# Ten layer norms of a six-stage transformer block on eight cores: residual in the accumulator, epsilon in the aggregation, turns by a scaled identity

### What is the reference?

```python
x = x + xattn0(_layernorm(x), ctx, masks)     # A, B: top-32 attention, S4D convolution, two norms with gain, GELU MLP
x = x + attn0(_layernorm(x))                  # C: 16 heads, latent K and V
x = x + ffn0(_layernorm(x))                   # D: 8 routed experts and a shared one
x = x + xattn1(_layernorm(x), ctx, mask)      # E: 16 heads over 1601 context rows
x = x + attn1(_layernorm(x))                  # F: top-64 of 80 keys, heads mixed, bias bo
x = x + ffn1(_layernorm(x))                   # G: ReLU MLP, then (t - mean) * rsqrt(var + 1e-5) * gamma + beta

def _layernorm(x):  # no gain, eps 1e-5
    return (x - mean(x)) / sqrt(var(x) + eps)
```

### What does the change do?

The helper `layernorm` is split. Stages D to G no longer add the residual on VectorE: TensorE multiplies X by the identity into the bank that holds the block's output, statistics are read from PSUM, and ScalarE copies the sum to X (`residual_out`). Epsilon goes into `bn_aggr` as a third group of statistics, with count 0. The mean is subtracted while GpSimd takes the power; then a diagonal matrix `diag = ident * rstd` is made, and the turn is a product with it, in halves of 128 channels, each in a bank of its own, copied by ScalarE and VectorE. The first product of a stage waits for one half at a time. In B and G the second norm's output is added to X in the same instruction as the gain, with beta added to X beforehand. The fillers are placed anew: 7 to 4 in B's end, 4 more after C's first products, one less at C's end; one value moves from E's entry to its pieces.

```diff
-        def layernorm(dve, v, own, name, src, dst, ready=None, gain=None, signal=None):
-            n = LAYERNORMS.index(name) + 1
+        def stats(dve, v, own, name, src, ready=None):
             if ready is not None:
                 own.need(ready)
             own.step(v.bn_stats(bn[:, 0:6], src))
-            own.step(v.bn_aggr(bn[:, 6:8], bn[:, 0:6]))
-            v.tensor_scalar(bn[:, 8:9], bn[:, 7:8], EPS, None, ALU.add).then_inc(S["ln_var"], 1)
...
+            v.bn_aggr(bn[:, 9:11], bn[:, 0:9]).then_inc(S["ln_var"], 1)
+            dve.wait_ge(S["ln_var"], LAYERNORMS.index(name) + 1)
+        def root(dve, name):
+            dve.wait_ge(S["ln_rstd"], LAYERNORMS.index(name) + 1)
+        MEAN, VAR, RSTD = bn[:, 9:10], bn[:, 10:11], bn[:, 11:12]
+        def centred(v, name, src, gain=None):
+            dst = xn if gain is None else work
             if gain is None:
-                dve.wait_ge(S["ln_rstd"], n)
-                i_ = v.tensor_scalar(dst, src, bn[:, 6:7], bn[:, 9:10], ALU.subtract, ALU.mult)
+                i_ = v.tensor_scalar(dst, src, MEAN, None, ALU.subtract)
             else:
-                own.step(v.scalar_tensor_tensor(dst, src, bn[:, 6:7], gains[:, gain, :], ALU.subtract, ALU.mult))
-                dve.wait_ge(S["ln_rstd"], n)
-                i_ = v.scalar_tensor_tensor(dst, dst, bn[:, 9:10], gains[:, gain + 1, :], ALU.mult, ALU.add)
-            i_.then_inc(S[signal], 1)
+                i_ = v.scalar_tensor_tensor(dst, src, MEAN, gains[:, gain, :], ALU.subtract, ALU.mult)
+            i_.then_inc(S["xn"], 1)
+        def scales(dve, v, name):
+            root(dve, name)
+            v.tensor_scalar(diag, ident, RSTD, None, ALU.mult).then_inc(S["diag"], 1)
+        def second_half(dve, v, stage):
+            dve.wait_ge(S["x_tp"], halves_turned(stage, 1))
+            v.tensor_copy(xnT[:, 1, :], PS[:, TURN_BANK[stage][1], 0:P]).then_inc(S["xT1"], 1)
+        def first_half(act, stage):
+            act.wait_ge(S["x_tp"], halves_turned(stage, 0))
+            cp(xnT[:, 0, :], PS[:, TURN_BANK[stage][0], 0:P]).then_inc(S["xT0"], 1)
+        def residual_out(act, stage, bk):
+            act.wait_ge(S["xn"], XT.index(stage) + 2)
+            cp(X[:], PS[:, bk, 0:D]).then_inc(S["X_sb"], 1)
         MADE = {name: n for n, name in enumerate(("ones", "bias_ones", "A_half", "minus16", "ident16", "ones16", "film_rows"), 1)}
-        XN, XT = "ACDEFG", "ABCDEFG"
+        XT = "ABCDEFG"
+        TURN_BANK = {"B": (0, 6), "C": (0, 1), "D": (1, 2), "E": (0, 3), "F": (1, 2), "G": (6, 7)}
+        def halves_turned(stage, half):
+            return 2 * XT.index(stage) + half
         LAYERNORMS = ("A0", "B1", "B2", "B3", "C0", "D0", "E0", "F0", "G0", "G1")
         def rstd(pool, g, name):
             pool.wait_ge(S["ln_var"], LAYERNORMS.index(name) + 1)
-            g.tensor_tensor(bn[:, 9:10], bn[:, 8:9], mhalf[:], ALU.pow).then_inc(S["ln_rstd"], 1)
+            g.tensor_tensor(RSTD, VAR, mhalf[:], ALU.pow).then_inc(S["ln_rstd"], 1)
         def pe_turn(pe, bk, x):
             for c in range(2):
                 i_ = pe.transpose(PS[:, bk, c * P:(c + 1) * P], x[:, c * P:(c + 1) * P], ident)
             return i_
+        def pe_scaled_turn(pe, mm, stage, x, biased=False):
+            pe.wait_ge(S["xn"], XT.index(stage) + 1)
+            pe.wait_ge(S["diag"], XT.index(stage))
+            for c in range(2):
+                mm(PS[:, TURN_BANK[stage][c], 0:P], x[:, c * P:(c + 1) * P], diag, start=not biased, stop=True
+                   ).then_inc(S["x_tp"], 1)
...
         VALUE_STEPS = [(b, c) for b in range(B) for c in range(NJ)]
-        EARLY, IN_NORM, IN_QUERIES = 19, 22, 24
-        BEFORE_PIECE = (10, 13)
-        VALUE_BANK = [4 + n % 4 for n in range(IN_NORM)] + [6, 7, 6, 7]
+        EARLY, IN_NORM, IN_QUERIES = 19, 21, 23
+        BEFORE_PIECE = (7, 10, 13)
+        VALUE_BANK = [4 + n % 4 for n in range(IN_NORM)] + [6, 7, 6, 7, 6]
...
         def dve_A(dve, v, own):
+            v.memset(bn[:, 6:8], 0.0)
+            own.step(v.memset(bn[:, 8:9], EPS * D))
             dve.wait_ge(S["x_in"], 16)
-            layernorm(dve, v, own, "A0", X[:], xn, signal="xn")
+            stats(dve, v, own, "A0", X[:])
+            root(dve, "A0")
+            v.tensor_scalar(xn, X[:], MEAN, RSTD, ALU.subtract, ALU.mult).then_inc(S["xn"], 1)
...
             pe_key(pe, mm, 15)
             pe_key(pe, mm, 16)
-            pe.wait_ge(S["B_h"], 1)
-            pe_turn(pe, 0, work).then_inc(S["x_tp"], 1)
-            pe_fill(pe, mm, 1)
+            pe.wait_ge(S["gains_in"], 16 * 2)
+            for c in range(2):
+                mm(PS[:, TURN_BANK["B"][c], 0:P], gains[0:1, 3, c * P:(c + 1) * P], ones[0:1, :], start=True, stop=False)
+            pe_scaled_turn(pe, mm, "B", work, biased=True)
+            o = PS[:, 1, 0:D]
+            mm(o, ident, xn, start=True, stop=False)
             pe.wait_ge(S["wB2_in"], 16)
-            pe.wait_ge(S["xT"], XT.index("B") + 1)
             for c in range(8):
                 cs = slice(c * P, (c + 1) * P)
-                i_ = mm2(PS[:, 2 + c // 4, (c % 4) * P:(c % 4 + 1) * P],
-                         [wB2["w1"][:, k, cs] for k in range(2)], [xnT[:, k, :] for k in range(2)])
+                product = mm2 if c else partial(both_halves, pe, mm, "B")
+                i_ = product(PS[:, 2 + c // 4, (c % 4) * P:(c % 4 + 1) * P],
+                             [wB2["w1"][:, k, cs] for k in range(2)], [xnT[:, k, :] for k in range(2)])
                 if c % 4 == 3:
                     i_.then_inc(S["hid_psum"], 1)
-            o = PS[:, 1, 0:D]
-            mm(o, ones[0:1, :], row_of["b2_0"], start=True, stop=False)
+            mm(o, ones[0:1, :], row_of["b2_0"], start=False, stop=False)
             for c in range(8):
                 if c % 4 == 0:
                     pe.wait_ge(S["hid"], c // 4 + 1)
                 i_ = mm(o, hid[:, c, :], wB2["w2"][:, c, :], start=False, stop=c == 7)
             i_.then_inc(S["y_psum"], 1)
-            pe_fill(pe, mm, 6)
+            pe_fill(pe, mm, 4)
...
             own.step(v.tensor_tensor(xf, PS[:, 1, 0:D], film_scale, ALU.mult))
             own.need(m)
             m = own.mark(v.tensor_tensor(xn, xn, xf, ALU.add))
-            layernorm(dve, v, own, "B2", xn, work, m, gain=2, signal="B_h")
+            stats(dve, v, own, "B2", xn, m)
+            centred(v, "B2", xn, gain=2)
+            scales(dve, v, "B2")
+            second_half(dve, v, "B")
+            own.step(v.tensor_tensor(X[:], X[:], gains[:, 5, :], ALU.add))
+            y = PS[:, 1, 0:D]
             dve.wait_ge(S["y_psum"], XT.index("B"))
-            m = own.mark(v.tensor_tensor(xn, xn, PS[:, 1, 0:D], ALU.add))
-            layernorm(dve, v, own, "B3", xn, work, m, gain=4, signal="B_out")
+            stats(dve, v, own, "B3", y)
+            own.step(v.scalar_tensor_tensor(work, y, MEAN, gains[:, 4, :], ALU.subtract, ALU.mult))
+            root(dve, "B3")
+            v.scalar_tensor_tensor(X[:], work, RSTD, X[:], ALU.mult, ALU.add).then_inc(S["B_out"], 1)
             dve.wait_ge(S["B_out"], 1)
-            own.step(v.tensor_tensor(X[:], X[:], work, ALU.add))
...
         def pe_C(pe, mm, mm2):
-            pe.wait_ge(S["xn"], XN.index("C") + 1)
-            pe_turn(pe, 0, xn).then_inc(S["x_tp"], 1)
+            pe_scaled_turn(pe, mm, "C", xn)
             pe.wait_ge(S["wC_in"], 16)
-            pe.wait_ge(S["xT"], XT.index("C") + 1)
             xs = [xnT[:, c, :] for c in range(2)]
-            mm2(PS[:, 1, 0:P], [wC["adown"][:, c, :] for c in range(2)], xs).then_inc(S["C_lat_psum"], 1)
+            both_halves(pe, mm, "C", PS[:, 3, 0:P], [wC["adown"][:, c, :] for c in range(2)], xs
+                        ).then_inc(S["C_lat_psum"], 1)
             mm2(PS[:, 2, 0:D], xs, [wC["aq"][:, c, :] for c in range(2)])
+            pe_fill(pe, mm, 4)
             pe.wait_ge(S["C_latT"], 2)
             mm(PS[:, 2, D:2 * D], latT, wC["akv"][:, 0:D], start=True, stop=True).then_inc(S["C_qk_psum"], 1)
             for b in range(2):
...
                     bs = slice(b * T, (b + 1) * T)
                     i_ = mm(PS[bs, 2, i * 32:(i + 1) * 32], prT[:, i, bs], vz[:, b, i, :], start=True, stop=True)
             i_.then_inc(S["C_o_psum"], 1)
+            o = PS[:, 0, 0:D]
+            mm(o, ident, X[:], start=True, stop=False)
             pe_fill(pe, mm, 1)
             pe.wait_ge(S["C_oc"], 1)
             pe_turn(pe, 3, flat(oc)).then_inc(S["C_oc_tp"], 1)
             pe.wait_ge(S["C_ocT"], 1)
-            mm2(PS[:, 0, 0:D], [ocT[:, c, :] for c in range(2)], [wC["ao"][:, c, :] for c in range(2)]
-                ).then_inc(S["y_psum"], 1)
-            pe_fill(pe, mm, 3)
+            mm(o, ocT[:, 0, :], wC["ao"][:, 0, :], start=False, stop=False)
+            mm(o, ocT[:, 1, :], wC["ao"][:, 1, :], start=False, stop=True).then_inc(S["y_psum"], 1)
+            pe_fill(pe, mm, 2)
...
         def act_C(act):
```

(152 more changed lines are left out.)

2 lines of the change are left out of this document (1 added, 1 removed).

### What does the profiler show before the change?

The page is one execution under the profiler, slowest core; times in us unless marked ns, Lnnn a source line. Parts: engine busy times, 40 slices in busy tenths (PEclk is TensorE's granted clock), DMA queues, the critical chain, the costliest instruction groups (busy, mean ns, idle before and its releaser), DMA issues.

```text
span 312.3 us, 6323 instructions; the slowest of 8 cores (303.0 to 312.3 us)
## 1 busy us (share of the span) xinstructions
PE 273.4 (88%) x2663; PEld 198.8 (64%) x2663; DVE 178.4 (57%) x372; ACT 126.9 (41%) x244; POOL 76.9 (25%) x123
## 2 busy tenths in 40 slices
PE   8599979989999898977999989598999988968792
PEld 8244536656888666856878875266666848826582
DVE  4669999699983033134536437966888131384203
ACT  4146474257651233522432024235565803267030
POOL 1659987697361000010000040200000000000000
PEclk9789995699997899995999999759999999989979
DMA  7997000000634595998011059500000007000000
GB/s 172 266 357 284 9 0 0 0 3 0 188 157 145 181 211 102 205 249 353 8 41 65 0 201 336 128 2 2 5 5 2 6 0 271 2 0 0 0 2 17
DMA packets 11591, 31.04 MB, mean 99 GB/s; under 512 B 3653, under 2 KB 7753, under 8 KB 10539
## 3 DMA queue, kind: packets, MB, share of 16 engines
q1 hardware_dynamic: 11268, 30.37, 33.2%
q10 hardware_dynamic: 296, 0.28, 0.3%
HBM read 25.38 MB, written 0.13 MB: 82 GB/s over the span
## 4 chain that ended last, share of the span: by engine, by line
PE 54%; DVE 18%; ACT 8%; issue 6%; DMA 6%; POOL 3%; SPq 3%; ACTq 0%; POOLq 0%; DVEq 0%
PE PS L550 5%; DVE keys_region L1595 4%; PE PS L1398 4%; PE PS L1425 4%; PE PS L1446 3%; DMA z_region<-keys_region 3%; DVE z_region L844 3%; DVE z_region L841 3%; SPq L1842 3%; PE PS L1920 3%; ACT z_region L342 3%; PE PS L408 3%; ACT keys_region L342 3%; DMA z_region<-in_ssm 3%; PE PS L1921 2%
## 5 line engine op out<-in xcount | busy, mean ns | idle before, releaser
L377 POOL TENSOR_TENSOR bn<-bn,mhalf 128x1 f32<-128x1 f32 x10 | 6.2, 621 | 177.3 <-DVE bn L359 177.3
L342 ACT ACTIVATE z_region<-PS 128x256 f32<-128x256 f32 (+9 forms) x42 | 24.3, 618 | 44.5 <-PE PS L381 18.4
L1595 DVE TENSOR_REDUCE keys_region<-PS 128x1 f32<-128x401 f32 (+1 forms) x64 | 33.8, 570 | 8.9 <-PE PS L1398 8.4
L342 ACT ACTIVATE keys_region<-PS 128x400 bf16<-128x400 f32 (+8 forms) x48 | 21.2, 480 | 35.4 <-PE PS L409 20.8
L1551 ACT ACTIVATE keys_region<-PS 124x1024 f32<-124x1024 f32 (+1 forms) x28 | 26.6, 964 | 20.1 <-PE PS L1425 19.9
L841 DVE MAX8 z_region<-z_region 128x8 f32<-128x1601 f32 x16 | 29.2, 1827 | 3.6 <-PE PS L550 2.2
L844 DVE MATCH_REPLACE8 z_region<-z_region 128x1601 f32<-128x1601 f32 x16 | 29.0, 1811 | 0.0
L342 ACT ACTIVATE values_region<-PS 124x256 f32<-124x256 f32 (+2 forms) x28 | 11.9, 429 | 30.5 <-PE PS L456 27.1
L1398 PE MATMUL PS<-z_region,keys_region 97*64 97x400 bf16 (+1 forms) x128 | 21.5, 377 | 1.8 <-DVE keys_region L1595 0.8
L1425 PE MATMUL PS<-keys_region,z_region 100*64 100x128 bf16 (+2 forms) x416 | 18.2, 234 | 1.3 <-ACT keys_region L342 1.2
L527 PE MATMUL PS<-z_region 128*128 128x512 f32 (+1 forms) x32 | 16.6, 604 | 3.1 <-DMA z_region<-in_ctxT 3.1
(11 more groups left out here) (324 smaller groups left out, 523.3 us busy)
## 6 DMA issues: line engine op xcount, KB each, us to landing
z_region<-keys_region SPq DMA_DIRECT2D x24, 200.1 KB, 4.8
w_region<-in_wD SPq DMA_DIRECT2D x1, 4008.0 KB, 16.9
w_region<-in_wF SPq DMA_DIRECT2D x1, 3072.0 KB, 13.2
z_region<-in_ctx SPq DMA_DIRECT2D x2, 1152.0 KB
w_region<-in_wB SPq DMA_DIRECT2D x1, 2048.0 KB, 9.2
values_region<-in_wG SPq DMA_DIRECT2D x1, 2048.0 KB, 9.9
w_region<-in_wB SPq DMA_DIRECT2D x1, 1792.0 KB
z_region<-in_ctxT SPq DMA_DIRECT2D x2, 800.5 KB, 10.1
```

The source lines that it names most:

```text
L342: return nc.scalar.activation(o, i, ACT.Copy, scale=scale)
L1595: v.tensor_reduce(emx[s % 2][:, n // len(PIECES), n % len(PIECES):n % len(PIECES) + 1], PS[:, piece_bank(s, n), 0:js[1] - js[0]], AXX, ALU ...
```

### What were the times without the change?

| | |
|---|---|
| median of 3 runs | 311.75 us (311.63 to 316.69) |
| profiled execution, slowest core | 312.3 us span; cores 303.0 to 312.3 us |
| mean granted TensorE clock | 0.918 on the slowest core, 0.918 to 0.959 over the cores |
| busy: PE, DVE, ACT, POOL | 273.4, 178.4, 126.9, 76.9 us |
| chain that ended last | PE 54%, DVE 18%, ACT 8%, issue 6%, DMA 6%, POOL 3% |

### What happened to the run time?

Run time went up by 1.4%.

| | before | changed |
|---|---|---|
| median | 314.22 us (4 runs, 311.63 to 317.16) | 315.74 us (4 runs, 314.39 to 316.85) |
| profiled execution, span of the slowest core | 312.3 us | 313.7 us |
| spans of the eight cores | 303.0 to 312.3 us, mean 307.8 | 301.4 to 313.7 us, mean 306.9 |
| busy: PE, DVE, ACT, POOL | 273.4, 178.4, 126.9, 76.9 us | 278.9, 179.2, 128.0, 75.8 us |
| chain: PE, DVE, POOL, issue, ACT, DMA | 54, 18, 3, 6, 8, 6% | 54, 21, 8, 6, 5, 3% |

The ratio is 1.0142, interval 1.008 to 1.0203: slower, where 1% faster was forecast. The ratio sets three executions of the changed kernel (315.25, 316.22 and 316.85 us) against the two fast ones of the kernel before (311.63 and 311.75), whose other two took 316.69 and 317.16; the medians of all executions lie 0.5% apart. In the profiled executions the mean of the cores fell by 0.9 us while the slowest one rose by 1.4.

What follows compares the result with a forecast made beforehand. TensorE was taken to bound most stages, waiting at each layer norm on one serial chain. Savings of 4.9 us less 1.3 for identity products and 0.3 for fillers gave 3.3: 311.75 to 308.4 us, range 305.8 to 311.2.

Steps and rivals of the forecast that it cites:

- 4.9 us saved at the entries to D, E, F, G and at the last norm: Shorter serial chain at the norms: 0.95 us at each of four entries, 1.1 us at the last norm.
- 1.3 for identity products: Cost on TensorE: about 0.45 us each on the path in D and E, 0.1 to 0.3 each in F and G.
- 0.3 for fillers: Loss in C: four fillers in the wait for the stacked keys end by 142.4 us at worst; up to 0.6 possible.
- its way to 314 us: Slower case: half-clock fillers end 2 us past the keys, identity products cost 0.9 us, D to G save nothing; slower 0.03.
- the wait for the keys: In C: TensorE finishes first products at 139.0 us, the DMA releases ScalarE at 141.64; savings before it are lost.
- The norm that enters E: One of four entries counted at 0.95 us saved: add and epsilon off the chain, cheaper scaling, half the copy.

### Why was the prediction wrong?

The forecast was 308.4 us from 311.75, a gain of 3.3 us: 4.9 us saved at the entries to D, E, F, G and at the last norm, less 1.3 for identity products and 0.3 for fillers. Measured was a ratio of 1.0142, a slower kernel, with a median of 315.74 us.

**The step that failed is the last one: that 3.3 us off the chain of one core is 3.3 us off the slowest core.** Its sum has no term for what TensorE's clock does to the slowest core. The main cause of the measured outcome is the granted clock of TensorE in F and G. In the profiled execution of the changed kernel four cores have a mean of 0.73 to 0.85 in F and G (about 0.81 or less from 260 us on), and the slowest takes 60.9 us from F's norm to the end where four others need 52.3: 8.6 us. The slowest core of the kernel before needs 55.9. Without those 8.6 us the core would have ended at about 305. In each of the four runs the slowest core had a mean clock of 0.90 to 0.91. Which cores it hits changes; it was there in each of three profiled executions of the changed kernel (two pairs, two pairs, one pair). The forecast named a lower clock as its way to 314 us, but by fillers at half the clock in C and dearer identity products, and gave slower a chance of 0.03; that 314 us lies near the measured time is luck.

Without the low clock the change is a gain. Cores outside low pairs (neighbouring cores that both have a mean clock under 0.92) ended at a median of 305.1 us where the kernel before had 308.9, and on a second chip at 306.1 against 308.1: 3.8 and 2.0 us. That this lies near 3.3 is luck in part, as the next paragraphs show: the stretches before F were longer and not shorter, and the end of the kernel gained more than was counted.

The Trainium skill, "TensorE: Matmul & The Clock Gate", section "Seeing it yourself", tells of a third level beside full and half: a peak-current limiter at 13/16 of the clock, for a whole die, once three of its cores run dense products. The trace agrees in the level, 0.81, and not in the scope: in the profiled execution two neighbouring cores of each die were at it while the other two stood at 1.00. Two runs without a profile fit the rule better: in one of 343.25 us, of the changed kernel, and in one of 347.21 us, with longer norms, all four cores of one die had a mean clock of 0.78 to 0.81, the other die 0.90 or more.

**What brings 0.81 on is only partly shown.** The four products that add the residual in C to F are not needed for it: without them four cores were at 0.81 all the same. The shorter pauses of TensorE fit: with the statistics taken three times at four norms, TensorE's work unchanged, no core was at 0.81 in the profiled execution and 2 of 24 pairs had a low mean clock. Against it stand three things. With the fillers moved and the norms short the one profiled execution had no 0.81 either, which the pauses do not explain. With the old norms and their pauses, but the fillers placed as in the change, 6 of 16 pairs were low. And on a second chip the kernel before had low pairs about as often (14 of 68, changed 14 of 52), and there the ratio was 0.9936 (0.9868 to 1.0005). So the first ratio is not the last word on the change: it lies between a little faster and a little slower, as the clock falls. Pairs of which both cores lie under 0.90, a mean that no core without 0.81 had in a profiled execution, were 7 of 92 with the change and 1 of 120 before, five of the seven in six runs on one chip. Whether the change itself makes the low clock more frequent stays open.

**Savings ahead of F's norm, counted at about 1.2 us net, were a loss of 1.3.** The 1.2 are two entries of 0.95 us and the add of F's norm at 0.45, less 0.9 for two identity products and 0.3 for fillers. From B's second norm to F's the cores took 136.2 us, before 134.9. Three terms were mis-sized:

- Fillers in C, counted at 0.3 us. The forecast read the wait for the keys from one core, the slowest, where the DMA held C's copy up for 4.3 us; on its neighbour it was 4.6 us, on the other six cores 1.1 to 2.5. Four fillers, 3.5 us, put the copy 0 to 2.9 us behind them, 1.5 on average. (By the forecast's own figures, too, fillers that end at 142.4 lie 0.8 us behind the keys at 141.64, and not 0.6.) Where the keys come late the fillers are a gain, which the forecast did not count either: before, TensorE idled for 3.2 and 3.5 us on two cores and then ran at half the clock, 2.3 us lost in C, and with the fillers it does not. With the fillers moved back to the ends of B and C the copy was released by the DMA again, and C's norm to D's fell from 26.6 to 24.9 us on average; but fillers at C's end delayed D's turn by 1.4 us, so that from B's second norm to F's the cores took 136.4 us, no less than with the fillers in the wait. That this kernel took 0.9877 (0.9762 to 0.9991) of the time before rests on two runs in which no pair was low, and not on the place of the fillers.
- Identity products, counted in D and E and not in C. In C TensorE goes from the product to the fillers without a wait, so this one is on the path as well: leaving it out took 0.4 us off C and 0.4 off D. The add saved at D's entry is paid back one for one. The estimate of 0.45 us each was right.
- The norm that enters E, counted at 0.95 us. It gained only the 0.45 us of the add. GpSimd first runs a memset of 0.95 us that the old add and statistics had hidden, and the diagonal takes 1.05 us beside the next memset, against 0.29 at G's entry, as the scaling of the whole tile had taken 1.12 there and 0.41 at G's entry. The filler moved from there into E's pieces adds about 0.9 us of TensorE work where TensorE is the chain: E's norm to F's rose from 75.7 to 76.5 us.

**Right in mechanism and in size: from F's norm to the end.** There the rest was counted, 4.9 less 2.35 us saved and 0.4 for the identity products of F and G, 2.15 us net. At full clock it took 52.3 us, before 54.3 on the one core at full clock: 2.0 us. The gain was in fact larger on most cores, 3.6 to 5.1 us: before, seven of eight fell to 1.2 GHz for a stretch behind G's norm, which took them to 12.4 us instead of 10.7, and with the change those at the full level no longer do. That the shorter pause does this is not shown: TensorE idles for 1.17 us before G's turn instead of 1.83, but with the statistics taken three times it idled for 2.1 us and six of eight cores kept the full clock there.

### What carries over to other kernels?

Read a wait on every core before work is put into it: one that was 4.3 us long on the slowest core was 1.1 to 2.5 us on six of eight. Measure a moved piece of work from a norm before it to one well behind it: what came off C here came back in D. Count an addition done by TensorE as free only where TensorE waits for another engine directly behind it; everywhere else it moves the cost. When the slowest of eight cores is the time, compare the same stretch on all cores with its granted clock first: two microseconds off every core vanish behind a core that gets 0.8 of the clock for its last 50 us.

### What did the hardware show beyond that?

- The granted clock has a level of 0.81 beside 1.00 and half. It came on neighbouring pairs of cores, on both dies at about the same moment in one execution (260 to 262 us), and then lasted to the end of the kernel; in others it came at about 130 and 185 us, and once it ended in F.
- A pause of TensorE can have a price beyond its length. 2.69 us of idle time at C's norm, with fillers taken away before it, was followed by products of 1.06 us instead of 0.6. 3.2 to 4.2 us of idle time in the wait for the keys ended at a clock of 0.50, which lasted until 148 us on the core that resumed at 142.2, and the rest of C took 20.6 us instead of 18.3. 3.6 us of added VectorE work cost 5.3 us.
- The same 128x128 VectorE scaling takes 0.29 us alone, 0.45 beside a GpSimd memset of 0.46 us and 1.05 beside two memsets of 1.95 us together. The Trainium skill, "GPSIMD Engine Reference", section "1. Specifications", says that GpSimd shares its SBUF interfaces with VectorE and contends with some of its instructions; the trace agrees (1.05 against 0.29 us).
